# Token tower: word rows gathered into a buffer of all sequences, and attention lists in a new order

**Trace summary.** How to read it: one execution, slowest core, us unless ns; L and a number is a source line. 1 busy time by engine, 2 the same in 40 slices (tenths; PEclk the granted TensorE clock), 3 DMA queues, 4 the chain that set the end, 5 groups by cost and what they waited for, 6 DMA issues and landing times.

```text
span 372.1 us, 10046 instructions
## 1 busy us (share of the span) xinstructions
PE 290.2 (78%) x3518; PEld 263.1 (71%) x3518; DVE 216.7 (58%) x609; ACT 193.4 (52%) x584; POOL 215.6 (58%) x327
## 2 busy tenths in 40 slices
PE   0016999799798798999751089999699899999970
PEld 0016878588587687888531089999699899999960
DVE  0825677578477657755447657778966534435420
ACT  1211687487577668778721044445467454545510
POOL 4577767777777777621150254665666576665431
PEclk9997899899899989999975569999999999999995
DMA  6270011512131523020316031333266223433000
GB/s 182 35 243 13 12 23 23 185 38 91 35 101 38 162 61 100 28 88 27 105 57 250 14 86 26 54 56 52 41 148 146 42 45 51 58 56 42 2 0 0
DMA packets 17664, 26.21 MB, mean 70 GB/s; under 512 B 4400, under 2 KB 14096, under 8 KB 17616
## 3 DMA queue, kind: packets, MB, share of 16 engines
q0 software_dynamic: 8832, 8.28, 14.4%
q1 hardware_dynamic: 8784, 17.29, 14.4%
HBM read 19.65 MB, written 7.01 MB: 72 GB/s over the span
## 4 chain that ended last, share of the span: by engine, by line
PE 56%; POOL 15%; DVE 11%; issue 8%; ACT 3%; DMA 3%; SPq 0%; DVEq 0%; POOLq 0%; ACTq 0%
PE bank L927 20%; PE bank L1149 17%; PE bank L1002 5%; POOL we L375 4%; PE bank L921 3%; POOL xn L394 3%; PE bank L947 3%; POOL rstd L387 2%; PE bank L993 2%; ACT probs L496 2%; PE bank L922 2%; POOL we L373 2%; POOL we L370 1%; DVE k_sb L657 1%; DVE stage L805 1%
## 5 line engine op out<-in xcount | busy, mean ns | idle before, releaser
L452 POOL DMA_INDIRECT out<-y,idx_out x34 | 55.6, 1635 | 52.0 <-DVE y L880 49.4
L1149 PE MATMUL bank<-e,stage 128*128 x408 | 73.8, 331 | 0.8 <-DVE yb L876 0.8
L569 ACT ACTIVATE stage<-bank,b_sb 128x128 f32<-128x128 f32 x204 | 56.9, 368 | 26.3 <-PE bank L927 26.3
L1149 PEld LDWEIGHTS bank<-e,stage 128*128 128x128 f32 x408 | 65.5, 190 | 1.0 <-issue 1.0
L927 PE MATMUL bank<-xg_hi,w 128*128 128x128 f16 x612 | 62.3, 222 | 0.0
L927 PE MATMUL bank<-xg_lo,w 128*128 128x128 f16 x408 | 60.2, 222 | 0.0
L496 ACT ACTIVATE probs<-bank,negmax 128x128 f32<-128x128 f32 x192 | 53.2, 388 | 9.6 <-DVE negmax L620 9.5
L927 PEld LDWEIGHTS bank<-xg_hi,w 128*128 128x128 f16 x612 | 53.0, 100 | 0.4
L440 POOL DMA_INDIRECT xg<-xrows,idx_in x34 | 35.7, 1051 | 26.6 <-DVE idx_in L818 16.6
L876 DVE TENSOR_TENSOR yb<-bank,b_sb 128x192 f32<-128x192 f32 x34 | 12.2, 358 | 53.2 <-PE bank L1149 48.5
L620 DVE TENSOR_REDUCE negmax<-bank 128x3 f32<-128x384 f32 x64 | 31.2, 550 | 20.3 <-PE bank L947 20.3
(11 more groups left out here) (200 smaller groups left out, 681.6 us busy)
## 6 DMA issues: line engine op xcount, KB each, us to landing
w_f<-in_wexp SPq DMA_DIRECT2D x8, 768.0 KB, 4.5
e<-in_wexp SPq DMA_DIRECT2D x8, 576.0 KB, 4.7
xrows<-xn SPq DMA_DIRECT2D x16, 128.0 KB, 1.7
out<-h SPq DMA_DIRECT2D x16, 96.0 KB, 1.6
stage<-in_wqkvp SPq DMA_DIRECT2D x2, 576.0 KB, 5.3
b_sb<-in_b SPq DMA_DIRECT2D x1, 768.0 KB, 4.5
xg<-xrows,idx_in POOLq DMA_INDIRECT x34, 3.1
out<-y,idx_out POOLq DMA_INDIRECT x34, 3.6
```

Source lines behind the costliest of these rows:

```text
L452: pool.indirect_dma_start(out=out, out_offset=bass.IndirectOffsetOnAxis(ap=idx_out[:, o:o + 1], axis=0), in_=y[:, o % YB, :], in_offset=No ...
L569: ins = act_e.activation(act[:, par, f * P:(f + 1) * P], bank[:, 2 * par + half, (f % 3) * P:(f % 3 + 1) * P], ACT.Gelu, bias=b1_sb[:, ds( ...
L1149: ins = pe.matmul(to, act[:, 1 - par, c * P:(c + 1) * P], wide(e_2[:, ds(found[o], 1), c * D:(c + 1) * D]), start=(c == 0), stop=(c == FC ...
```

**Starting point.**

- Median of 3 runs: 375.06 us (374.13 to 375.7)
- Profiled execution: its time, its span: 374.04 us, 372.1 us
- TensorE busy: 290.2 us, 78%
- VectorE busy: 216.7 us, 58%
- GpSimd busy: 215.6 us, 58%
- ScalarE busy: 193.4 us, 52%
- First scores of the first and of the last tile: 34.12 us, 176.17 us
- First gather of the experts' rows issued: about 210.9 us

**Reference program.**

```python
e = word_emb[ids] + pos_emb[:128] + type_emb[types]
h = layer_norm(e) * gamma + beta
h = h + attention(norm(h), w_qkv) @ w_proj.T + b_proj     # softmax over 128 keys, 12 heads of 16
x = norm(h)
# two routers over x; each token: its best expert of 4 (common),
# and for tokens beyond 512 per common expert also the best of 4 others (unique)
out = h + gelu(x @ W1[e] + b1[e]) @ W2[e] + b2[e] (common, and unique where dropped)
```

**Modification.**

`h` now has a place for every sequence instead of six, and the word rows are gathered straight into it without an addition in the DMA, the first three before anything else. GpSimd (VectorE for the first four) prepares type plus position in a ring of four, `base`, and GpSimd adds it to the gathered rows in place; the first norm is done in place too. Mean and factor have two places each, and the second norms subtract the mean, so no negated mean is computed. The lists of all five engines are rewritten: the scores go in two halves of two bands each, the values of the tile before in one stretch of four bands, and the queue issues some loads at other places. Buffers for biases move into `stage`. Cut to the core:

```diff
-HB = 6
+BB = 4
+EARLY = 4
...
-        we = sb("we", [P, 2, D], F32)
-        hg = sb("hg", [P, D], F32)
-        h = sb("h", [P, HB, D], F32)
+        h = sb("h", [P, NT, D], F32)
+        base = sb("base", [P, BB, D], F32)
...
-        at_step = {i: n for n, i in enumerate((-1, 2, 5, 8, 11, 14, 16, 17))}
+        at_step = {i: n for n, i in enumerate((-2, -1, 1, 3, 5, 7, 9, 11))}
...
 # GpSimd
+            def word_rows(n):
+                pool.indirect_dma_start(
+                    out=h[:, n, :], out_offset=None, in_=word,
+                    in_offset=bass.IndirectOffsetOnAxis(ap=ids_sb[:, n:n + 1], axis=0)).then_inc(s_word[n % 4], 16)
+            def base_rows(n):
+                upto(pool, s_e, n - BB + 1)
+                pool.tensor_scalar(base[:, n % BB, :], ty[:, 1, :], types_f[:, n:n + 1], None,
+                                   ALU.mult).then_inc(s_tsel, 1)
+                pool.wait_ge(s_tsel, n - EARLY + 1)
+                pool.tensor_tensor(base[:, n % BB, :], base[:, n % BB, :], pos_sb[:, :], ALU.add).then_inc(s_base, 1)
+            def embedding(n):
+                pool.wait_ge(s_word[n % 4], 16 * (n // 4 + 1))
...
+                pool.tensor_tensor(h[:, n, :], h[:, n, :], base[:, n % BB, :], ALU.add).then_inc(s_e, 1)
...
+            word_rows(0)
+            word_rows(1)
+            word_rows(2)
             pool.wait_ge(s_emb, 16 * 3)
...
-            def embed(j, par):
-                pool.tensor_tensor(we[:, par, :], ty[:, 1, :], types_f[:, ds(j, 1)].broadcast_to([P, D]),
-                                   ALU.mult).then_inc(s_tsel, 1)
...
-                pool.tensor_tensor(we[:, par, :], we[:, par, :], pos_sb[:, :], ALU.add).then_inc(s_e0, 1)
...
-                pool.indirect_dma_start(
-                    out=we[:, par, :], out_offset=None, in_=word,
-                    in_offset=bass.IndirectOffsetOnAxis(ap=ids_sb[:, j:j + 1], axis=0),
-                    compute_op=ALU.add).then_inc(s_word, 16)
...
-                    if within(j + 2, NT):
-                        pool.wait_ge(s_hg, j + 1)
-                        pool.wait_ge(s_word, 16 * (j + 2))
-                        embed(j + 2, j % 2)
...
+            def body(i):   # each only where the tile exists
+                rstd_of(0, i + 2)
+                embedding(i + 3)
+                centred(xn, h, 1, i + 1)
+                rstd_of(2, i - 4)
+                word_rows(i + 5)
+                centred(xn2, h2, 2, i - 4)
+                base_rows(i + 4)
+                rstd_of(1, i + 2)
...
 # ScalarE
+            def body(i):
+                queries(i)
+                turned(i - 1, 1)
+                turned(i - 1, 3)
+                turned(i - 1, 2)
+                if i in at_step:
+                    piece_hi(at_step[i])
+                rows_hi(i + 1)
+                exps(i, 0)
+                # x2t of i - 4, o_t of i - 1
+                exps(i, 1)
+                exps(i, 3)
+                turned(i, 0)
+                exps(i, 2)
...
 # VectorE, the order of a step
+                # h2 of i - 3, stats 1 of i + 2, logits of i - 5, stats 2 of i - 3, aggregate 1
+                maxima(i, 0)
+                # aggregate 0 of i + 3, t_lo of i + 1
+                maxima(i, 1)
+                # aggregate 2
+                maxima(i, 3)
+                maxima(i, 2)
+                # piece_lo, k_sb of i + 1, h of i + 3 (both parts), stats 0 of i + 4,
+                # rden and att of i - 1, v_sb of i + 1
...
 # TensorE, the order of a step
+                scores(i, 0)
+                # T transposes: att of i - 2, xn of i + 1
+                scores(i, 1)
+                # transposes of xn2 of i - 4, then all values of i - 1
+                heads_of(QC, T_BANK, s_K)
+                turn(i, 0)
+                # transposes of o_t of i - 1
+                heads_of(0, Q_BANK, s_Q)
+                turn(i, 1)
+                # V of i + 1, logits of i - 4, projection of i - 2
+                turn(i, 3)
+                turn(i, 2)
```

More of the change, by code:

```diff
@@ L224, in build @@
         s_exp2 = sem("s_exp2")
-        s_word = sem("s_word")
+        s_word = [sem(f"s_word{n}") for n in range(4)]
         s_out0, s_x = sem("s_out0"), sem("s_x")
@@ L245, in build @@
         s_v, s_h2 = sem("s_v"), sem("s_h2")
-        s_S = [sem(f"s_S{r}") for r in range(RG)]
-        s_max = sem("s_max")
+        s_S = [sem(f"s_S{half}") for half in range(2)]
+        s_max = [sem(f"s_max{r}") for r in range(RG)]
         s_P = [sem(f"s_P{r}") for r in range(RG)]
@@ L270, in build, with each_step @@
         wide = lambda t: t.rearrange("p t d -> p (t d)")
-        def steps(engine, body):
-            for i in range(-3, NT + 4):
-                body(i, i % 2)
-        at_step = {i: n for n, i in enumerate((-1, 2, 5, 8, 11, 14, 16, 17))}
+        def each_step(body):
+            for i in range(-6, NT + 6):
+                body(i)
+        at_step = {i: n for n, i in enumerate((-2, -1, 1, 3, 5, 7, 9, 11))}
         at_tile = {i: 2 * E + n for n, i in enumerate((8, 11, 12, 13, 14, 15, 16, 17))}
@@ L316, in load_second @@
                 sp.dma_start(e_2[:, x, :], wexp[:, x * WE + 2 * F:(x + 1) * WE]).then_inc(s_exp2, 16)
-            sp.wait_ge(s_word, 16 * 2)
             load_first(0)
             load_first(1)
-            def body(i, par):
+            def body(i):
                 if at_step.get(i - 1, 0) in (1, 3):
                     load_first(at_step[i - 1] // 2 + 2)
-                if within(i - 1, 4 * E) and par == 1:
+                if within(i - 1, 4 * E) and i % 2 == 1:
                     load_second((i - 1) // 2)
[L327 to L337, removed]
+                n = i - 3
+                if within(n, NT):
+                    sp.wait_ge(s_h2, n + 1)
+                    upto(sp, s_out0, 16 * n)
+                    sp.dma_start(out[ds(n * P, P), :], h2[:, n % 2, :]).then_inc(s_out0, 16)
+                n = i - 4
+                if within(n, NT):
+                    sp.wait_ge(s_xn2, 2 * n + 2)
+                    upto(sp, s_x, 16 * n)
+                    sp.dma_start(xrows[ds(n * P, P), :], xn2[:, n % 2, :]).then_inc(s_x, 16)
+            each_step(body)
             sp.dma_start(wide(b2_sb[:, :, :]), b2.broadcast_to([P, 2 * E * D])).then_inc(s_b2, 16)
@@ L357, in _, with rstd_of, centred @@
             pool.iota(low_heads_i[:, :], pattern=[[0, 1]], base=0, channel_multiplier=1).then_inc(s_const, 1)
+            def word_rows(n):
[10 more added lines that the diff above has]
+                pool.wait_ge(s_word[n % 4], 16 * (n // 4 + 1))
+                if n < EARLY:
+                    pool.wait_ge(s_base0, n + 1)
+                else:
+                    pool.wait_ge(s_base, n - EARLY + 1)
+                pool.tensor_tensor(h[:, n, :], h[:, n, :], base[:, n % BB, :], ALU.add).then_inc(s_e, 1)
+            def rstd_of(m, n):
+                pool.wait_ge(s_mv[m], n + 1)
+                pool.tensor_scalar(vare[:, m, :], mv[:, m, n % 2, 1:2], EPS, None, ALU.add).then_inc(s_ve[m], 1)
+                pool.wait_ge(s_ve[m], n + 1)
+                pool.tensor_tensor(rstd[:, m, n % 2, :], vare[:, m, :], minus_half[:, :], ALU.pow).then_inc(s_rs[m], 1)
+            def centred(to, source, m, n, done):
+                pool.wait_ge(s_rs[m], n + 1)
+                for lo, at in ((0, 0), (P, D)):
+                    pool.tensor_scalar(to[:, at:at + D - lo], source[:, lo:], mv[:, m, n % 2, 0:1], rstd[:, m, n % 2, :],
+                                       ALU.subtract, ALU.mult).then_inc(done, 1)
+            pool.wait_ge(s_ids, 16)
+            word_rows(0)
+            word_rows(1)
+            word_rows(2)
             pool.wait_ge(s_emb, 16 * 3)
@@ L380, in rstd_of @@
[L380 to L395, removed]
@@ L419, in _ @@
-            steps(pool, body)
+            def body(i):
+                n = i + 2
+                if within(n, NT):
+                    rstd_of(0, n)
+                n = i + 3
+                if within(n, NT):
+                    embedding(n)
+                n = i + 1
+                if within(n, NT):
+                    upto(pool, s_T, n - 1)
+                    centred(xn[:, n % 2, :], h[:, n, :], 1, n, s_xn)
+                n = i - 4
+                if within(n, NT):
+                    rstd_of(2, n)
+                n = i + 5
+                if within(n, NT) and n >= 3:
+                    word_rows(n)
+                n = i - 4
+                if within(n, NT):
+                    upto(pool, s_X2, n - 1)
+                    upto(pool, s_x, 16 * (n - 1))
+                    centred(xn2[:, n % 2, :], h2[:, n % 2, :], 2, n, s_xn2)
+                n = i + 4
+                if within(n, NT) and n >= EARLY:
+                    base_rows(n)
+                n = i + 2
+                if within(n, NT):
+                    rstd_of(1, n)
@@ new lines, in queries, with exps @@
+            def queries(n):
+                if within(n, NT):
```

(250 more changed lines are left out.)

286 lines of the change are left out of this document (19 added, 267 removed).

**Effect.** Run time went down by 4.8%.

The kernel takes 357.06 us (median of 4 runs, 356.36 to 357.97) against 375.22 us before on the same chip: a ratio of 0.952, 95% interval 0.9487 to 0.9553, or 18.2 us less. The profiled execution has a span of 354.6 us. One run further down, the fourth of the kernel with the weights on ScalarE's queue, was slow at 600.92 us and stands in none of the ratios, which are of fast runs alone.

What follows compares the result with a forecast made beforehand. TensorE was taken to bound every attention step, at 8.7 us. Savings of 11.5 us in the steps and 9.6 at the start sum to 21, so 375 - 21 = 354 us, range 345 to 363.

Steps and rivals of the forecast that it cites:

- the steps: Fifteen attention steps, first to last scores: 142.05 us before, forecast 130.5, a saving of 11.5 us.
- the start: Time before the first scores: with three gathers out early, first score at 24.5 us, a saving of 9.6 us.
- routing and experts: The tail, routing and the experts' stage after attention were to keep their times.
- plain rows, issued ahead: Word-row gathers on GpSimd: plain, into a buffer per sequence, issued well ahead; steps near the late ones' 8.76 us.
- the wait for a buffer: GpSimd's list before the change: each embedding waits for a buffer, adds type and position, then issues its 1.7 us gather.
- TensorE stays the limit, GpSimd at about 7.7 us: Attention steps: GpSimd gains an addition, loses negated means, about 7.7 us per step, below TensorE's work.
- A step of 8.7 us: Attention steps: 8.7 us throughout, an estimate near the late steps; fifteen make 130.5 us.
- The swap of sizes on TensorE: Scores go in halves, values in one stretch; work hardly changes: four-band scores took 0.88 us, two-band values 0.85.
- The strongest way to the other side: New lists chain ScalarE and TensorE into an 11 us loop per step; kernel near 388 us; slower given 0.06.

**Why the prediction was right in its sum and wrong in its reason.**

The forecast was 354 us, 345 to 363, and the time is 357.06. Its direction and its size hold; the cause that it gave does not. Of its terms, the steps saved 13.1 us where 11.5 was forecast, the start 4.4 where 9.6 was, and routing and experts kept their time, as forecast. The two misses have opposite signs and partly cancel. That the sum came so close is in part luck: the new order of the lists and the norms by subtraction, neither of which the forecast priced, pulled against each other.

**The main cause of the 18.2 us is the new order of the engines' lists.** Put in alone, with the accumulating gathers and the norms of before, it takes 16.2 us off (358.60 against 374.83 us). Plain, early gathers on top of it take off 10.8 us more (358.60 to 347.80, with the norms by addition in both), and the norms by subtraction, which came with the change, cost 9.3 us of this again (347.80 to 357.06). The forecast named the gather instead: plain rows, issued ahead, were to free GpSimd and bring every step to the length of the late ones. That step failed. The gather put in alone, on the old lists, took off 3.3 us (371.74 against 375.03), and the loop in the chain of waits stayed: GpSimd's list, then the first norm's factor, VectorE's `h` and behind it the copy of the keys, TensorE's transposes, GpSimd's next norm. A cheaper issue (1.08 us for 1.70) inside this loop is paid back by the 0.59 us addition. Nor was there the wait for a buffer that the forecast put ahead of each embedding. In the kernel before, GpSimd stood idle ahead of the instruction that starts a tile's type plus position for 2.2 us in all, 2.0 of them once, for the first gather's landing (operands, count, busy us, mean ns, idle before):

```profile
L370 POOL TENSOR_TENSOR we<-ty,types_f 128x192 f32<-128x192 f32 x16 | 8.0, 502 | 2.2 <-DMA we<-in_word,ids_sb 2.0 <-POOL types_f L361 0.2
```

Of the 10.8 us that the same gather part is worth on the new lists, 4.8 lie at the first scores and most of the rest in the steps. So the parts are not additive: with the lists untied, GpSimd's own list is what the middle steps wait for, and a cheaper gather shortens it. Which move within the lists does it (the keys' copy ahead of `h`, the norm before attention one step behind its factor, the norm after it two steps later) was not tried apart, and stays open. The kernel with the new lists alone also gives every sequence a place of its own; on the old lists such places are part of the 3.3 us.

**"TensorE stays the limit, GpSimd at about 7.7 us" failed in the middle steps.** GpSimd was forecast at 7.7 us a step and was busy for 9.05 there (54.28 over six), and the steps took 9.63 us on average. The forecast took away the negated means (0.22 us each) and kept the norms' price; the subtraction that replaced them raised a pair of norm instructions from 0.88 to 1.6 us. With the negated mean and the addition put back, the kernel took 347.80 us, and from the fifth step on TensorE was busy all the time, at full clock, and a step took about 8.4 us. So the subtraction costs 9.3 us of what the change could have gained. That it is the operation, and not the place of the mean, shows in a kernel that copies the mean to the same place and subtracts it: 1072 ns for 192 columns, against 555 by addition.

**A step of 8.7 us: right as a mean, 8.60 measured, but not as a picture.** The forecast had every step at this length. The steps fall into three kinds: 7.15 us for the first four, where older tiles do not yet need their projections and second norms, 9.63 on average for six, 8.50 for five. The sum, 128.9 us, was forecast as 130.5. A part of the early gain goes with the clock: over its first four steps TensorE's granted clock was 0.88 of full speed (2.4 GHz) before and 1.00 after; before, TensorE was busy for 33.35 of 37.81 us there, after for 27.70 of 28.61.

**The start was mis-sized.** The first scores were forecast at 24.5 us and came at 29.64, so 4.4 us were saved and not 9.6. The chain there goes through the load of the attention weights, which landed at 13.65 us (8.99 before), behind seven small loads. Moving these weights to a queue of their own brought them to 7.09 us and left the first scores at 29.54 us, as the bias of the projection then came later and held up VectorE's first rows of type plus position (11.31 us instead of 9.28). The 4.4 us that did come are the early gathers' on the new lists: with accumulating gathers there, and the norms by addition in both, the first scores come 4.8 us later; on the old lists the plain gathers did not move them. The other 5 us of the forecast did not come: behind the gathers stand the loads, VectorE's first rows and GpSimd's first norm, and none of them alone sets the start.

**The swap of sizes on TensorE held.** Scores in two halves take 0.87 us each and the values in one stretch 0.79, where one stretch of scores had taken 0.88 and each half of the values 0.78 to 0.85. Routing and experts kept their time: 196.0 us from the last scores to the end, before and after.

**The strongest way to the other side,** a loop of about 11 us a step through ScalarE's exponentials, its copies and TensorE's transposes, did not appear as such. Two of the middle steps were as long as that, 11.49 and 11.46 us, but the chain of waits there is GpSimd's own list: TensorE waited 1.4 us for its norm, and worked on at a lower granted clock (0.85 as the mean of the step).

**What to carry to other kernels.**

When a chain of waits runs through one engine's long list, look at what stands ahead of the instruction that others wait for: here new lists alone were worth 16.2 us and a cheaper gather alone 3.3, and the cheaper gather paid only afterwards. When instructions are dropped by changing the form of another, price the new form from a row of its own: here two 0.22 us instructions went and 1.4 us came. A mean step can be right while the limit moves between engines, so read early, middle and late steps apart.

**What the runs showed of the hardware.**

On GpSimd the same two-operation instruction, with its operands in the same places, took 1072 ns for 192 columns and 582 ns for 64 as subtract and multiply, and 555 and 432 ns as add and multiply. Between the two widths that is about 3.8 ns a column by subtraction and 1.0 by addition. The Trainium skill, page "GPSIMD Engine Reference", section "3.1 Elementwise — side-by-side cycle accounting", gives about 2.6 cycles per element for a tensor_tensor add, which reads two tensors, a best case of about 1.8 for a tight loop, and 1.03 where the body is bound by its read and write ports. By the page's 1.2 GHz that is an estimate of 2.2, 1.5 and 0.9 ns a column. The addition here, at 1.0, is near the lowest of them; the subtraction, at 3.8, is above all three, and for it the measurement decides.

An indirect gather of 128 rows took 1.08 us of GpSimd's time when plain and 1.68 to 1.73 us when it adds to its destination (means of the kernels with either form).
